# Graph attention on one core: the gather's high probabilities as one product of 257 columns, its parts added by a second vector operation

### What is the reference?

```python
def layer(hidden, adj, a_0):                     # x: (8, 1024, 128), adj: (8, 1024, 1024)
    e_0 = leaky_relu(einsum('bid,bjd->bij', h * a_0[:, 0], h), 0.2)
    scores = where(adj == 1, e_0, -9e15)         # kinds 2 to 4 likewise with a_1 to a_3
    alpha = softmax(scores, axis=-1)
    return einsum('bij,bjd->bid', alpha, h)
x = layernorm(x + layer(x, adj, a_0), axis=-1)   # eps 1e-5
```

### What was edited?

The high probabilities are multiplied by all 257 columns of `x_pair` at once. The result in PSUM then holds the low-part sums in columns 0 to 127 and the high-part sums with the row sum in 128 to 256; the low probabilities' product adds to the latter alone. VectorE makes the residual from columns 128 to 256 into a new tile `y_part`, and a second operation, `residual_rest`, adds columns 0 to 127. The order on VectorE is now residual, moments of the step before, `residual_rest`, `eps_parts`, statistics.

```diff
-        y = sb("y", [P, Y_SLOTS, D + 4])
+        y_part = sb("y_part", [P, 2, D + 4])
+        y = sb("y", [P, Y_SLOTS, D])
...
+        part_ready = sem("part_ready")
...
-                pe.matmul(place[:, 0:D + 1], pT_hi[:, g % 2, pj], x_pair[:, b % 2, j, D:2 * D + 1],
-                          start=(j == 0), stop=False)
-                pe.matmul(place[:, 0:D], pT_hi[:, g % 2, pj], x_pair[:, b % 2, j, 0:D], start=False, stop=False)
-                last = pe.matmul(place[:, 0:D + 1], pT_lo[:, g % 2, pj], x_pair[:, b % 2, j, D:2 * D + 1],
+                pe.matmul(place[:, 0:2 * D + 1], pT_hi[:, g % 2, pj], x_pair[:, b % 2, j, 0:2 * D + 1], start=(j == 0), stop=False)
+                last = pe.matmul(place[:, D:2 * D + 1], pT_lo[:, g % 2, pj], x_pair[:, b % 2, j, D:2 * D + 1],
                                  start=False, stop=(j == T - 1))
             last.then_inc(pv_ready, 1)
...
-            dve.scalar_tensor_tensor(y[:, g % Y_SLOTS, 0:D + 1], x_raw[:, b % X_SLOTS, t, :],
-                                     gather_place(g)[:, D:D + 1], gather_place(g)[:, 0:D + 1], op0=ALU.mult, op1=ALU.add).then_inc(y_ready, 1)
+            place = gather_place(g)
+            dve.scalar_tensor_tensor(y_part[:, g % 2, 0:D + 1], x_raw[:, b % X_SLOTS, t, :], place[:, 2 * D:2 * D + 1],
+                                     place[:, D:2 * D + 1], op0=ALU.mult, op1=ALU.add).then_inc(part_ready, 1)
+
+        def residual_rest(dve, g):
+
+            dve.wait_ge(part_ready, g + 1)
+            dve.tensor_tensor(y[:, g % Y_SLOTS, 0:D], y_part[:, g % 2, 0:D], gather_place(g)[:, 0:D], ALU.add).then_inc(y_ready, 1)
...
-            dve.wait_ge(y_ready, g + 1)
-            dve.scalar_tensor_tensor(eps_part[:, r:r + 1], y[:, r, D:D + 1], EPS, gather_place(g)[:, D:D + 1],
+            dve.scalar_tensor_tensor(eps_part[:, r:r + 1], y_part[:, g % 2, D:D + 1], EPS, gather_place(g)[:, 2 * D:2 * D + 1],
                                      op0=ALU.mult, op1=ALU.mult).then_inc(eps_ready, 1)
...
                 if g >= 2:
                     moments(dve, g - 2)
                 if g in range(1, G - 1):
+                    residual_rest(dve, g - 1)
                     eps_parts(dve, g - 1)
                     statistics(dve, g - 1)
...
             residual(dve, G - 2)
+            residual_rest(dve, G - 2)
...
             residual(dve, G - 1)
+            residual_rest(dve, G - 1)
```

### Where does the old version spend its time?

One profiled execution on the slowest core, in us unless ns is written; L12 is line 12 of the kernel. 1 busy time (PEld: TensorE's weight loads), 2 busy tenths in 40 slices (PEclk: granted clock), 3 DMA queues, 4 the chain that ended last, 5 costly groups with the idle time before them and its releaser, 6 DMA issues.

```text
span 250.8 us, 6907 instructions
## 1 busy us (share of the span) xinstructions
PE 241.4 (96%) x2519; PEld 190.3 (76%) x2520; DVE 222.2 (89%) x559; ACT 233.3 (93%) x291; POOL 221.6 (88%) x205
## 2 busy tenths in 40 slices
PE   6899999999999999999999999999999999999982
PEld 2367877887788788778878877877887788778782
DVE  1659999999999999999998999998999999898896
ACT  3799989999999999999999999999999999999893
POOL 2849789999999999999999999999999999999723
PEclk9999999999999999999999999999999999999999
DMA  6999345948485757958588675956569555920104
GB/s 178 364 354 357 99 159 173 172 165 250 154 226 170 230 166 199 227 151 249 171 220 167 210 245 130 231 191 217 173 201 227 149 170 170 192 64 3 44 1 125
DMA packets 41713, 46.06 MB, mean 184 GB/s; under 512 B 16976, under 2 KB 33360, under 8 KB 41680
## 3 DMA queue, kind: packets, MB, share of 16 engines
q1 hardware_dynamic: 40864, 45.03, 64.0%
q10 hardware_dynamic: 816, 0.59, 0.7%
HBM read 37.75 MB, written 4.19 MB: 167 GB/s over the span
## 4 chain that ended last, share of the span: by engine, by line
PE 84%; DVE 5%; ACT 4%; DMA 4%; issue 1%; POOL 1%; POOLq 0%; SPq 0%; ACTq 0%
PE ps_edge L492 30%; PE ps_trans L550 20%; PE ps_out L621 10%; PE ps_out L624 10%; PE ps_out L623 10%; PE ps_prep L368 2%; DMA x_pair<-hT 2%; DMA x_raw<-in_x 2%; ACT pT_hi L559 1%; DVE neg_scores L527 1%; ACT sloped L515 1%; ACT probs L537 1%; DVE pT_lo L567 1%; DVE pT_lo L592 1%; PE ps_out L782 1%
## 5 line engine op out<-in xcount | busy, mean ns | idle before, releaser
L473 POOL TENSOR_TENSOR sloped<-sloped,mask 128x1024 f32<-128x1024 f32 x60 | 128.3, 2138 | 10.6 <-ACT sloped L515 10.4
L492 PE MATMUL ps_edge<-hT 128*128 128x512 f16 x384 | 93.3, 379 | 0.7 <-DVE row_min L527 0.7
L567 DVE SCALAR_TENSOR_TENSOR pT_lo<-ps_trans,pT_hi 128x512 f16<-128x512 f32 x124 | 79.9, 686 | 12.5 <-ACT pT_hi L559 9.0
L621 PE MATMUL ps_out<-x_pair,pT_hi 128*128 128x129 f16 x496 | 87.1, 220 | 0.1
L624 PE MATMUL ps_out<-x_pair,pT_lo 128*128 128x129 f16 x496 | 87.1, 220 | 0.0
L623 PE MATMUL ps_out<-x_pair,pT_hi 128*128 128x128 f16 x496 | 87.0, 219 | 0.0
L527 DVE CUSTOM_DVE_ANT_0 neg_scores<-ps_edge,sloped 128x1024 f32<-128x1024 f32 x64 | 77.8, 1216 | 7.3 <-POOL sloped L473 5.0
L537 ACT ACTIVATE probs<-neg_scores,row_min 128x1024 f32<-128x1024 f32 x64 | 73.7, 1154 | 0.3 <-DVE row_min L527 0.2
L515 ACT ACTIVATE sloped<-ps_edge 128x1024 f32<-128x1024 f32 x64 | 65.9, 1030 | 7.9 <-PE ps_edge L492 4.8
L550 PEld LDWEIGHTS ps_trans<-ident,probs 128*128 128x128 f32 x496 | 57.2, 141 | 14.3 <-ACT probs L537 4.7
L461 POOL TENSOR_SCALAR mask<-adj_in 128x1024 bf16<-128x1024 int32 x63 | 65.8, 1045 | 0.8 <-DMA adj_in<-in_adj 0.7
(11 more groups left out here) (67 smaller groups left out, 128.2 us busy)
## 6 DMA issues: line engine op xcount, KB each, us to landing
adj_in<-in_adj SPq DMA_DIRECT2D x63, 512.0 KB, 3.9
out<-y_out SPq DMA_DIRECT2D x15, 256.0 KB, 4.3
x_raw<-in_x SPq DMA_DIRECT2D x7, 512.0 KB, 5.3
x_raw<-in_x ACTq DMA_DIRECT2D x1, 256.0 KB, 3.7
x_raw<-in_x SPq DMA_DIRECT2D x1, 256.0 KB, 4.8
adj_in<-in_adj ACTq DMA_DIRECT2D x1, 256.0 KB, 4.5
adj_in<-in_adj SPq DMA_DIRECT2D x1, 256.0 KB, 5.7
x_pair<-hT SPq DMA_TRANSPOSE x14, 5.3
```

Source lines behind the costliest of these rows:

```text
L473: pool.tensor_tensor(sloped[:, g % 2, c:N], sloped[:, g % 2, c:N], mask[:, g % MASK_SLOTS, c:N], ALU.add).then_inc(masked_ready, 1)
L492: last = pe.matmul(z[:, c:c + BANK], hT[:, b % 2, kind, rows], hT[:, b % 2, m, c:c + BANK], start=start, stop=stop)
L567: dve.scalar_tensor_tensor(pT_lo[:, g % 2, half], ps_trans[:, k * Q:(k + 1) * Q, :].rearrange("p t d -> p (t d)"), P_SCALE, pT_hi[:, g % 2 ...
L621: pe.matmul(place[:, 0:D + 1], pT_hi[:, g % 2, pj], x_pair[:, b % 2, j, D:2 * D + 1], start=(j == 0), stop=False)
```

### What were the times without the change?

| what | value |
|---|---|
| time, median of 3 runs | 253.91 us (253.87 to 254.74) |
| profiled execution: its own time / its span | 252.7 us / 250.8 us |
| granted clock of TensorE over the span | 0.998 |
| busy: TensorE / ScalarE / VectorE / GpSimd | 241.4 / 233.3 / 222.2 / 221.6 us |
| share of TensorE in the chain that ended last | 84% |
| gather's three products, 496 times each | 87.1, 87.0 and 87.1 us busy |
| residual of VectorE, 62 times | 21.5 us, 346 ns each |

### What happened to the run time?

The kernel now needs 1.3% more time.

The changed kernel takes 257.48 us (median of 6 runs, 255.82 to 257.78), the kernel before 253.37 us (median of 6, 252.68 to 254.74). The ratio is 1.013, 95% interval 1.010 to 1.017: slower by 1.3%, some 3 to 4 us. The profiled execution has a span of 256.0 us where the one before had 250.8.

A forecast was written before the change was run, and what follows sets the result against it. TensorE bound the kernel before; VectorE was to become the bound: 4.5 us over the middle, 1 us of waits and 0.6 us at the end, about 6 us, giving 260 us, between 255.5 and 266; slower 0.85.

The forecast's parts named there:

- The cost goes by columns, not by instructions: TensorE's gather: three products a block become two, columns stay 386; gain of a few ns a block, 1 to 2 us.
- the 1.46 us of six products of 512 columns: TensorE: about 0.48 ns a column, set beside about 0.44 ns in the gather, to show that columns set the cost.
- The operation on VectorE: One more VectorE operation in each row tile, reading PSUM after the residual: put at 0.31 us, since the statistics wait for it.
- VectorE as the bound: VectorE replaces TensorE as the bound: 4.5 us over the 225 us of the middle if VectorE never waits again.
- 37.41 + 3.4 = 40.8 us of work where there were 40: VectorE in a 40 us stretch: about 11 steps add 3.4 us to its busy 37.41, more than the stretch holds.
- the strongest case against the forecast: VectorE's idle time swallows the operation, nearer 0.2 us; TensorE stays the bound: 252.5 us; faster 0.07, same 0.08.
- those for ScalarE's high parts: VectorE's waits for ScalarE's high parts, 9.0 us in total before; 1 us of such waits was added.
- The end: The two residuals at the end, lying bare on the last chain: 0.6 us added.

### Why was the prediction right, and where its mechanism fell short?

Slower was forecast, by about 6 us to 260, with 255.5 to 266 as the range; 257.5 was measured. The direction, the range and the engine were right; the way to them was not. The main cause of the loss is the second residual operation on VectorE: with it alone, and the old three products, the kernel took 257.7 us against 254.3 before; with the wide product alone it took 252.4 us, 1.5 us less than before by the ratio of the runs. What the operation costs shows in "four steps", the time from the residual of one tile to that of the fourth after it, in which VectorE prepares one half of the next graph: 14.59 us before, 14.81 with the operation alone, 14.55 with the product alone, 14.79 with both. Tiles are counted as 4k to 4k + 3 below.

**The products.** "The cost goes by columns, not by instructions", with 1 to 2 us gained all the same: the sign was right, the size is open. With the wide product alone the ratio gives 1.5 us (0.6 to 2.4), the traces 0.04 us in four steps, 0.6 us over the run. The working compared unlike things: the 1.46 us of six products of 512 columns run to the modelled end of the last. From the start of the six to the start of the transposes behind them it is 1.29 us (122.71 to 124.00), 0.42 ns a column against 0.44 in the gather, so instructions do cost something. In the steps without preparation, which take 3.50 instead of 3.52 to 3.53 us, 0.02 to 0.03 us over eight blocks are about 3 ns for an instruction saved. The Trainium skill (TensorE: Matmul & The Clock Gate, section Wait — 56ns, not 53.3ns?) gives a product, besides its columns, a fixed 2.5 ns; by that 496 fewer would save an estimated 1.2 us. The 3 ns of this trace agree with its 2.5.

**The operation on VectorE.** It was put at 0.31 us a step. From the residual to the merge VectorE takes 0.91 us where it took 0.66: 0.25 us. The term was a quarter too large. The lines, before and after:

```profile
112.79 0.35 DVE L635 SCALAR_TENSOR_TENSOR y<-x_raw,ps_out 128x129 f32<-128x129 f32 x1
...
113.45 1.21 DVE L527 CUSTOM_DVE_ANT_0 neg_scores<-ps_edge,sloped 128x1024 f32<-128x1024 f32 x1
```

```profile
112.28 0.34 DVE L636 SCALAR_TENSOR_TENSOR y_part<-x_raw,ps_out 128x129 f32<-128x129 f32 x1
...
113.19 1.21 DVE L529 CUSTOM_DVE_ANT_0 neg_scores<-ps_edge,sloped 128x1024 f32<-128x1024 f32 x1
```

**VectorE as the bound.** "37.41 + 3.4 = 40.8 us of work where there were 40": this is the step that failed. VectorE came out at 39.16 of 40 us, and the stretch from the first to the 53rd residual, most of the run, grew by 2.4 us where some 5.5 were put there. In the changed kernel four steps take 14.79 us and hold one wait of VectorE, of 0.30 us (its line stands below). Its work alone thus takes 14.49 us, less than the 14.59 that four steps took before: by its amount the operation would have vanished in time in which VectorE had waited, which is what the strongest case against the forecast said (252.5 us). Nor did waits come on top: those for ScalarE's high parts fell from 9.0 to 6.9 us, where 1 us more was put. That the kernel is slower all the same comes by another way, so the direction is in part luck. With the operation in half of the tiles only, the same amount of work cost nothing when it lay in the tiles 4k and 4k + 1 (14.55 us for four steps, as with no such operation) and most of the loss in 4k + 2 and 4k + 3 (14.70).

What the traces show in its place is a release. The edge scores have two PSUM buffers, so TensorE's edge products wait until VectorE has merged the scores of two tiles earlier. Before, the edges started 0.20 to 0.25 us after the end of that merge, in the tightest of four steps. In the changed kernel it is 0.15 us once in four steps, and never less in any of the traces compared. So VectorE, late from its two preparation operations and delayed further by the new ones, holds TensorE up once in four steps, and TensorE and ScalarE bring the delay back to VectorE's next low parts. A wait of the gather for its PSUM place, seen in the same step, is not the cause: with a second place for that gather, four steps stayed at 14.79 us.

The lines of one such round, VectorE's low parts of tile 4k + 2, the end of the merge of 4k + 5, and the low parts of 4k + 6, before and after (there with the wait of 0.30 us, which is that of 4k + 5):

```profile
111.58 1.29 DVE L567 SCALAR_TENSOR_TENSOR pT_lo<-ps_trans,pT_hi 128x512 f16<-128x512 f32 x2 [0.32 <-ACT pT_hi L559]
...
118.42 0.08 DVE L527 DVE_READ_ACCUMULATOR2_ANT row_min<- 128x1 f32 x1
...
126.18 1.29 DVE L567 SCALAR_TENSOR_TENSOR pT_lo<-ps_trans,pT_hi 128x512 f16<-128x512 f32 x2 [0.28 <-ACT pT_hi L559]
```

```profile
115.02 1.29 DVE L569 SCALAR_TENSOR_TENSOR pT_lo<-ps_trans,pT_hi 128x512 f16<-128x512 f32 x2
...
122.17 0.08 DVE L529 DVE_READ_ACCUMULATOR2_ANT row_min<- 128x1 f32 x1
...
125.86 1.29 DVE L569 SCALAR_TENSOR_TENSOR pT_lo<-ps_trans,pT_hi 128x512 f16<-128x512 f32 x2 [0.30 <-ACT pT_hi L561]
...
129.81 1.29 DVE L569 SCALAR_TENSOR_TENSOR pT_lo<-ps_trans,pT_hi 128x512 f16<-128x512 f32 x2
```

The first part, on VectorE, grew from 6.92 to 7.23 us; the way back over TensorE and ScalarE shrank from 7.68 to 7.56, most of it in the distance from the merge to the edges. In the first part lie the new operations of 4k + 1 and 4k + 2. With that of 4k + 1 alone of the two it was 6.98 us, with that of 4k + 2 alone 7.15, so nearly all of the cost is that of 4k + 2; that of 4k + 1 mostly falls into a wait for high parts.

Why the way back takes the time it does is not settled. Taking one of three products out of the edges that the late merge releases, and putting off a normalisation of ScalarE that lies behind them, moved the wait by one step and gained nothing (14.82 us for four steps); the same relief one step later gained 0.10 us (14.69). Read with the trace afterwards, both fit a loop that runs from the merge over two sets of edge products and ScalarE's relu and high parts, and back to VectorE, with a second, nearly equal loop beside it. That reading is argued, not shown.

**The second time costs more.** With the operation done twice four steps took 15.28 us: 0.49 us for the second, 0.24 for the first beyond the product alone. VectorE was then busy for 39.67 of 40 us. Only there does its amount of work come near the bound that was forecast for the change itself.

**The end.** 0.6 us were forecast for the two last residuals. The last four tiles and what follows took 0.8 us more.

**What was not foreseen.** The median holds up to 1 us that is not the change's. Seven warm-up products at the start took 1.67 us in some executions and 3.19 in others, among kernels that begin with the same instructions, and the profiled one of the changed kernel lost 2.0 us to it. Without that some 3.1 us are left for the change. The case against the forecast, that VectorE's idle time swallows the operation, was thus some three quarters true: VectorE was busy for 13.3 us more, and 3.1 us show.

### What carries over to other kernels?

What an added operation costs on an engine that is busy for 93% of a stretch is not read off its free 7%: here the work fitted, and a part of it showed all the same. Look for the places where that engine releases a buffer to the engine that sets the pace, and measure the distance from the release to the start of what it frees, before the change and after. If the distance falls to its least value in some step, work that lies ahead of that point with no wait between can cost time, as that of one tile in four did here. Fusing two matmuls of the same stationary operand saved some 3 ns each here, 0.04 us in four steps; the operation that it needed on a second, nearly full engine cost 0.24.

### What did the runs show of the hardware?

- A VectorE operation on 128 x 128 float32 values took 287 ns with one operand in PSUM and one in SBUF, and 577 ns in the mean with both in SBUF. From tile 4 to tile 58 every one of the latter ended 0.14 to 0.15 us after a GpSimd operation that made or added the mask, and took 0.30 to 1.01 us; the last five, beside which no operation on the mask ran, took 0.28 to 0.29 us. The kernel with these operations, moved behind the release of the gather's place, took 272.5 us against 254.1 before. The Trainium skill (SBUF — State Buffer, section SBUF: two separate sides) says that a VectorE operation with two SBUF inputs and a GpSimd operation that reads SBUF exclude each other for a whole instruction. The trace agrees, with those numbers.
- TensorE's start is not the same from execution to execution: the seven warm-up products of 512 columns took 1.67 us in the kernel before and in the kernel with the second operation alone, 3.19 us in the changed kernel and in the one with the operation in 4k + 2 and 4k + 3, while the granted clock reads 1.00, the level of 2.4 GHz, from 6 to 11 us in all four. Nearly twice the time is what the step from 2.4 to 1.2 GHz would give; that row doesn't show it. The Trainium skill (TensorE: Matmul & The Clock Gate, section What's actually happening) says that the number of slow products at a start varies from run to run of one kernel. Each kernel here left one trace, so none shows it within a kernel; the times fit, since the eight runs with the operation in 4k and 4k + 1 lie at 252.90 to 253.06 us or at 254.62 to 254.79 and nowhere between.
